# Residual block with masked attention product and NVFP4-quantised gated FFN: order of the first loads, the gate/up weight scale by TensorE, mask and attention weight inside the quantising passes

## Chip, cores and metric

One NeuronCore of one Trainium2 chip. The metric is the device time of one launch in microseconds (us), as the median of several runs.

## What is computed

x has 2 x 1024 rows of 512. It is normalised, and three things are added to it.

```python
xn = _layernorm(x, axis=-1)
x = x + attn(xn) + ffn(xn)
# attn
elem_mask = repeat(mask.reshape(16, 32, 16, 32).sum(axis=(1, 3)) > 0, 32, 32)
attn = einsum('bsk,nk->bsn', data, weight * elem_mask)         # 512 x 512
# ffn; nvfp4_qdq: tensor scale max|x|/(448*6), scale per 16 (max/6, clipped), 8 levels; last 128 columns kept
xq = nvfp4_qdq(x2[:, up_reorder_index], 128)
wg = nvfp4_qdq(w_gate[:, up_reorder_index], 128)               # 1376 x 512
wu = nvfp4_qdq(w_up[:, up_reorder_index], 128)
h = silu(xq @ wg.T) * (xq @ wu.T)
hq = nvfp4_qdq(h[:, down_reorder_index], 128)
out = hq @ nvfp4_qdq(w_down[:, down_reorder_index], 128).T * mlp_output_scale
out = out + x2 @ lr_A @ lr_B
```

The scale of a quantised tensor needs the largest magnitude of the whole tensor before its first element can be quantised.

## The kernel before, in words

The program is written by hand, engine by engine; each engine runs its list in order and waits on named semaphores. Rows are split into 16 tiles of 128 (t), gate and up weights into 22 tiles of 128 rows (j, in six groups of 4, 4, 4, 4, 3, 3: `WG`). Products use halves: each operand is a high and a low fp16 part, three matmuls per step (`three`, L587 to L591).

The front of the kernel, to which the change belongs, has three parts.

1. **First turns** (`FIRST`, L75). GpSimd gathers the weight rows (`load_w`, L462) in the order of `down_reorder_index`, SyncE loads x (`load_x`, L337), mask and attention weight (L345, L347). TensorE turns each 128 x 512 tile with four 128 x 128 transposes (`turn4`, L582) into one of four PSUM banks (`RING`). ScalarE copies turned weights out (`w_copy`, L1467), and SyncE stores them to DRAM by group (`store_w`, L360), from where GpSimd gathers them back in the order of `up_reorder_index` (`gather_w`, L453). VectorE takes the statistics of x (`stats`, L974), ScalarE normalises (`norm`, L1459), and each turned x tile is written as a high part by ScalarE (`norm_high`, L1463) and a low part by VectorE (`norm_low`, L1001). VectorE also takes the maxima of the weight groups (`w_max`, L1006) and of x (`x_max`, L1012), sums the mask (L1028), multiplies the attention weight by the block flags (L1036); TensorE adds the turned attention weight to the low-rank product in banks 1 to 4 (L654, called `w1` below), and VectorE takes its maximum (L1062).
2. **The weight scale.** Maxima over the 128 partitions are taken by GpSimd (`overall`, L444, an all-reduce per scalar, behind the gather of the first weight group in its queue), then VectorE works out `winv` (L1070 to L1076), for which ScalarE waits (L1513) before it scales rows of the gathered weights (`rows`, L1515).
3. **The passes.** `START` (L78) lists ten tiles: weight tiles 0 to 5, x tiles 0 and 1, weight tiles 6 and 7. Pass i of the loop (VectorE L1133, TensorE L734, ScalarE L1567) quantises tile i and takes the head (maxima, clip, inverse, scaled) of tile i + 1. A tile goes: TensorE turn, VectorE head, ScalarE `kept` (last 128 columns) and `magic` (L955, a square that rounds), VectorE `shifted`, `level`, `dequantised`, TensorE turn back, ScalarE high part (`high2`), VectorE low part (`low2`, L1100). Between these, the passes carry the second turns (`SECOND`, L76; two PSUM banks, 5 and 6), the norm halves of x8 to x15 (in passes 0 to 3), and the attention products of tiles 0 to 7 (`attn`, L635, twelve matmuls each, in passes 1 to 8; results by `attn_out`, L1480). `w1_low` (L1084) writes the low half of `w1` ahead of pass 0.

Behind the passes comes stage 1: `gate_up(0, 0, 0)` (L694), the first gate/up product of 24 matmuls, then `pair0`, in which TensorE makes two such products per step beside the quantising of more tiles. Stages for the other columns, for w_down, and for the down product follow; the change touches none of them.

The GpSimd list has the indirect gathers and the all-reduces in one queue, the SyncE list all plain loads and stores in one queue.

## Time and profile before

| | us |
|---|---|
| median of 3 runs | 550.27 |
| lowest, highest | 547.31, 551.69 |
| profiled execution | 553.52 |
| span of the profiled execution | 551.6 |

The span runs from the first to the last instruction of the core; the profiled execution's own time is 1.9 us longer. The page gives for each engine its busy time and its share of the span, then the span in forty slices of 13.8 us with a digit for the busy tenths of each. PEclk is the clock granted to TensorE: 1.00 is 2.4 GHz, 0.50 is 1.2 GHz, and a value between is a mean over both. Releasers in brackets are inferred. A timeline row stands for one or several equal instructions that follow each other; its duration runs from the first start to the last end.

### The profile page before, as it was taken

What the parts mean: (1) busy time and instruction counts of PE and PEld (TensorE: products, weight loads), DVE (VectorE), ACT (ScalarE), POOL (GpSimd) and SP (SyncE); (2) the same over time, 40 slices, a digit from 0 to 9 for tenths busy, and PEclk for the clock granted to TensorE, in tenths of its full rate; (3) what the DMA queues carried; (4) which work ended last, traced back from release to release, by engine and by line L of the source; (5) the groups of instructions that cost most, each with busy time, mean ns of one, the idle gap of its engine ahead of it and who ended that gap; (6) DMA issues with size and microseconds to landing.
All of it is one profiled execution on the core that took longest, in us unless ns stands there. A gap on an engine that the chain in (4) does not pass through costs nothing.

```text
span 551.6 us, 7436 instructions
## 1 busy us (share of the span) xinstructions
PE 482.3 (87%) x2574; PEld 266.2 (48%) x2574; DVE 399.5 (72%) x672; ACT 211.1 (38%) x365; POOL 142.1 (26%) x145
## 2 busy tenths in 40 slices
PE   4762488979999999999998979999985989999993
PEld 2561355535555554555444456666432434444441
DVE  2897889938888775677776588783786998999400
ACT  2744565734444443333322221322353434444300
POOL 6732600203333330000720000000124434434410
PEclk9986589979999999999999989999998899999997
DMA  8999864761111110122757000002586568977862
GB/s 260 375 406 365 270 211 153 246 227 38 38 39 38 58 57 1 64 90 78 222 105 219 11 10 1 1 1 77 116 128 91 107 108 143 139 130 122 138 115 38
DMA packets 82668, 69.45 MB, mean 126 GB/s; under 512 B 51665, under 2 KB 64977, under 8 KB 82609
## 3 DMA queue, kind: packets, MB, share of 16 engines
q1 hardware_dynamic: 72672, 40.00, 26.7%
q0 software_dynamic: 9968, 29.10, 22.1%
q8 instruction: 16, 0.26, 0.2%
q14 instruction: 12, 0.09, 0.1%
HBM read 35.33 MB, written 26.41 MB: 112 GB/s over the span
## 4 chain that ended last, share of the span: by engine, by line
PE 64%; DVE 12%; DMA 8%; issue 4%; SPq 4%; ACT 4%; POOL 2%; POOLq 0%; DVEq 0%; ACTq 0%
PE ps L589 19%; PE ps L591 18%; PE ps L590 18%; PE ps L580 8%; DMA RX<-RW 4%; SPq L356 2%; POOL RH L464 1%; SPq L422 1%; DMA RH<-in_L_ffn_w_up_dram,dix 1%; DVE amx L1015 1%; PE ps L685 1%; DMA out_dram<-qd 1%; SPq L365 1%; DMA gate_up_turned_dram<-RH 1%; DVE RW L1102 1%
## 5 line engine op out<-in xcount | busy, mean ns | idle before, releaser
L590 PE MATMUL ps<-RW,RX 128*128 128x512 f16 (+1 forms) x432 | 156.4, 362 | 0.0
L589 PE MATMUL ps<-RW,RX 128*128 128x512 f16 (+1 forms) x416 | 150.7, 362 | 2.2 <-DVE RW L1102 2.2
L591 PE MATMUL ps<-RW,RX 128*128 128x512 f16 (+1 forms) x416 | 150.1, 361 | 0.0
L589 PE MATMUL ps<-RD,RX 128*128 128x512 f16 x176 | 68.4, 389 | 12.4 <-DMA RX<-RW 9.8
L1164 DVE SCALAR_TENSOR_TENSOR RH<-ps,sc,RH 128x512 f32 (+2 forms) x48 | 32.6, 680 | 51.7 <-ACT RH L1594 51.7
L591 PE MATMUL ps<-RD,RX 128*128 128x512 f16 x176 | 68.5, 389 | 0.0
L590 PE MATMUL ps<-RD,RX 128*128 128x512 f16 x176 | 68.4, 389 | 0.0
L580 PE MATMUL ps<-ident,RH 128*128 128x128 f32 x272 | 45.9, 318 | 24.7 <-ACT RH L1518 16.1
L1594 ACT ACTIVATE RH<-ps,sc 128x512 f32<-128x512 f32 (+2 forms) x48 | 30.7, 640 | 89.4 <-PE ps L591 89.4
L590 PEld LDWEIGHTS ps<-RW,RX 128*128 128x128 f16 (+1 forms) x432 | 42.7, 99 | 39.4 <-issue 0.8
L591 PEld LDWEIGHTS ps<-RW,RX 128*128 128x128 f16 (+1 forms) x416 | 41.0, 99 | 41.4 <-issue 1.3
L589 PEld LDWEIGHTS ps<-RW,RX 128*128 128x128 f16 (+1 forms) x416 | 41.1, 99 | 39.6 <-issue 3.7
L580 PEld LDWEIGHTS ps<-ident,RH 128*128 128x128 f32 x272 | 37.3, 164 | 31.9 <-ACT RH L1518 13.2
L552 POOL TENSOR_TENSOR RW<-RW,hb 128x1248 f32<-128x1248 f32 x15 | 34.6, 2307 | 59.5 <-DVE RW L1372 52.0
L889 DVE TENSOR_REDUCE small<-ps 128x24 f32<-128x384 f32 (+1 forms) x42 | 26.7, 637 | 23.7 <-PE ps L685 21.8
L446 POOL PARTITION_ALL_REDUCE sc<-sc x7 | 2.5, 390 | 143.6 <-DVE sc L1339 106.3
L589 PEld LDWEIGHTS ps<-RD,RX 128*128 128x128 f16 x176 | 17.6, 100 | 38.8 <-issue 17.8
L1362 DVE SCALAR_TENSOR_TENSOR ps<-RH,RW 128x512 f32<-128x512 f32 (+1 forms) x48 | 30.4, 692 | 0.6
L1170 DVE TENSOR_REDUCE hb<-RH 128x32 f32<-128x512 f32 (+2 forms) x48 | 28.6, 623 | 0.3
L591 PEld LDWEIGHTS ps<-RD,RX 128*128 128x128 f16 x176 | 17.5, 100 | 21.7 <-issue 1.6
L590 PEld LDWEIGHTS ps<-RD,RX 128*128 128x128 f16 x176 | 17.6, 100 | 20.2 <-issue 1.9
L1368 DVE SCALAR_TENSOR_TENSOR ps<-RW,ps 128x1248 f32<-128x1248 bf16 (+2 forms) x18 | 23.6, 1311 | 1.4 <-ACT RW L1687 1.4
(161 smaller groups left out, 741.3 us busy)
## 6 DMA issues: line engine op xcount, KB each, us to landing
RH<-in_L_attn_data_dram SPq DMA_DIRECT2D x8, 512.0 KB, 10.0
x_turned_dram<-RX SPq DMA_DIRECT2D x16, 256.0 KB, 5.2
gate_up_turned_dram<-RH SPq DMA_DIRECT2D x3, 1024.0 KB, 11.6
out_dram<-qd POOLq DMA_DIRECT2D x12, 256.0 KB, 4.8
RD<-in_L_ffn_w_down_dram SPq DMA_DIRECT2D x1, 2752.0 KB, 10.8
w_down_turned_dram<-RH SPq DMA_DIRECT2D x10, 256.0 KB, 2.1
out_dram<-RH SPq DMA_DIRECT2D x8, 256.0 KB, 3.2
out_dram<-in_L_attn_data_dram POOLq DMA_DIRECT2D x2, 1024.0 KB, 10.5
```

Source lines behind the costliest of these rows:

```text
L356: sp.dma_start(xt_dram[g][k * P:(k + 1) * P, :].rearrange("p (t n) -> p t n", t=NT // NG), xt[:, g * NT // NG:(g + 1) * NT // NG, k, :, :] ...
L552: g.tensor_tensor(blocks(bq[t % 2][:, 0:QH]), blocks(ba[t % 2][:, 0:QH]), spread(hb[:, t, 0:NBH], NBH), ALU.mult).then_inc(QB.dq, 1)
L580: return nc.tensor.transpose(dst, src, ident[:, :])
L589: nc.tensor.matmul(dst, lh, rh, start=first, stop=False)
L590: nc.tensor.matmul(dst, lh, rl, start=False, stop=False)
L591: return nc.tensor.matmul(dst, ll, rh, start=False, stop=last)
L889: nc.vector.tensor_reduce(self.bmax, blocks(self.src), AX.X, ALU.max, apply_absolute_value=True).then_inc(self.Z.bmax, 1)
L1164: V.scalar_tensor_tensor(out=tile_of(hc[c], t), in0=ps[:, (3, 1, 1)[c] + 2 * p, 0:n], scalar=xu, in1=tile_of(hc[c], t), op0=ALU.mult, op1= ...
L1170: V.tensor_reduce(hb[:, bass.ds(t, 1), at // BLOCK:(at + n) // BLOCK].rearrange("p a b -> p (a b)"), blocks(tile_of(hc[c], t)), AX.X, ALU. ...
L1362: return V.scalar_tensor_tensor(out=blocks(pa[t % 2][:, at:at + n]), in0=blocks(part), scalar=LEVEL, in1=spread(rec[t % 3][:, b:b + n // B ...
L1368: return V.scalar_tensor_tensor(out=a, in0=bz[t % 2][:, cols], scalar=FLOOR, in1=a, op0=ALU.add, op1=ALU.add)
L1594: A.activation(tile_of(hc[c], t), ps[:, (2, 0, 0)[c] + 2 * p, 0:n], ACT.Silu, scale=xg).then_inc(h_silu, 1)
```

## The change

- SyncE: all of x is loaded first, behind x the two small index and scale loads in the middle; mask and attention weight are loaded behind the stores of the first two weight groups, into another buffer (the one of w_down, `RD`). Stores of x, weights and attention results are in another order.
- `FIRST` has weight tiles 8 to 11 between x3 and x4, and no mask; `SECOND` begins with weight tile 12. `SLOTS` says which second turns stand in which pass: none in pass 2, x8 to x15 in passes 3 to 6, weight tiles 16 to 21 in passes 7 to 9. They use one PSUM bank (6). Turned-back tiles use bank 5 instead of 1 (`BACK`). `AHEAD` says which attention products stand in which pass.
- The gate/up weight scale: VectorE reduces the six group maxima to two columns, TensorE turns these into one row (two matmuls), VectorE reduces the row, TensorE spreads the two values over the partitions with a row of ones, VectorE scales and inverts both at once. GpSimd's two all-reduces for it are gone; its first is now that of the output scale.
- VectorE: the statistics of x8 to x15 and their scale and shift are worked out before the weight scale. The mask sum stands behind the scale, mask flags and product behind the head of tile 0, the maximum of `w1` and `x_max(1)` in pass 0, its scale in pass 1, `w1_low` in pass 2.
- TensorE: the mask matmul stands between the first two start turns, the sum of `w1` in pass 0.
- ScalarE normalises x8 to x15 ahead of the passes; in a pass the second copy stands ahead of `kept` and `magic` of the next tile.

The core of the diff:

```diff
-    FIRST = [("w", j) for j in range(8)] + [("x", 0), ("mask", 0)] + [("x", t) for t in range(1, NT // 2)]
-    SECOND = [("w", j) for j in range(8, 16)] + [("x", t) for t in range(NT // 2, NT)] + [("w", j) for j in range(16, NW)]
+    FIRST = ([("w", j) for j in range(8)] + [("x", t) for t in range(4)] + [("w", j) for j in range(8, 12)] +
+             [("x", t) for t in range(4, NT // 2)])
+    SECOND = [("w", j) for j in range(12, 16)] + [("x", t) for t in range(NT // 2, NT)] + [("w", j) for j in range(16, NW)]
+    BACK = 5
+    SLOTS = [(0, 1), (2, 3), (), (4, 5), (6, 7), (8, 9), (10, 11), (12, 13), (14, 15), (16, 17)]
+    AHEAD = [(), (), (), (0,), (1,), (2,), (3,), (4, 5), (6,), (7,)]
...
+            pe.wait_ge(s_amax[3], 2)
+            for m in range(2):
+                h = nc.tensor.matmul(ps[0:1, 0, m * P:(m + 1) * P], w_parts[:, m:m + 1], ident[:, :], start=True,
+                                     stop=True)
+            h.then_inc(s_gmax[3], 1)
+            pe.wait_ge(s_amax[4], 1)
+            nc.tensor.matmul(ps[:, 0, 0:2], ones_row, w_row, start=True, stop=True).then_inc(s_gmax[4], 1)
...
+            v.wait_ge(s_gmax[3], 1)
+            V.tensor_reduce(w_row, ps[0:1, 0, 0:2 * P].rearrange("p (m n) -> p m n", m=2), AX.X,
+                            ALU.max).then_inc(s_amax[4], 1)
+            v.wait_ge(s_gmax[4], 1)
+            link(V.tensor_scalar(w_scale, ps[:, 0, 0:2], 1.0 / top, TINY, ALU.mult, ALU.max))
+            link(V.reciprocal(w_inverse, w_scale))
...
+                slots = SLOTS[i]
+                if slots:
+                    second_turn(slots[0])
                 if i == 0:
+                    w1_sum()
+                if i == 3:
                     pe.wait_ge(s_w1l, 1)
-                if 1 <= i <= EARLY:
-                    attn(i - 1, (i - 1) % 2)
+                for t in AHEAD[i]:
+                    attn(t, t % 2)
+                if slots:
+                    second_turn(slots[1])
                 start_turn_back(i)
```

What stands in a row on VectorE around the weight scale and the first tile, before (L1076 writes the inverse scale, L1015 is `x_max(1)`, L889 to L911 the head of tile 0, L1086 `w1_low`):

```order
L1065 TENSOR_REDUCE sc<-osc 128x1
L1070 TENSOR_SCALAR sc<-sc 128x1 x2
L1071 RECIPROCAL sc<-sc 128x1
L1072 RECIPROCAL sc<-sc 128x1
L1076 COPY winv<-sc 128x4 x4
...
L1081 TENSOR_SCALAR sc<-sc 128x1
L1015 TENSOR_REDUCE amx<-RH 128x1
L889 TENSOR_REDUCE small<-ps 128x24
L896 TENSOR_SCALAR small<-small 128x24
L901 RECIPROCAL small<-small 128x24
L911 SCALAR_TENSOR_TENSOR qa<-ps,small 128x384
L1086 SCALAR_TENSOR_TENSOR RW<-ps,sc,RW 128x2048
```

And now (L1070 reduces the turned row, L1078 writes the inverse scale, L1081 sums the mask, L907 to L929 are the head, L1086 and L1089 mask flags and product):

```order
L1068 TENSOR_REDUCE sc<-wmx 128x1 x2
L1070 TENSOR_REDUCE sc<-ps 1x2
L1075 TENSOR_SCALAR sc<-ps 128x2
L1076 RECIPROCAL sc<-sc 128x2
L1078 COPY winv<-sc 128x8 x2
L1078 COPY winv<-sc 128x6
L1081 TENSOR_REDUCE RW<-RD 128x64
L907 TENSOR_REDUCE small<-ps 128x24
...
L929 SCALAR_TENSOR_TENSOR qa<-ps,small 128x384
L1086 TENSOR_SCALAR RW<-ps 128x64
L1089 TENSOR_TENSOR RD<-RD,RW 128x2048
```

`x_max(1)` and `w1_low` have moved behind, into passes 0 and 2; the mask's three steps have come in around the first tile.

On ScalarE, passes 6 to 8 before (L1477 copies a second weight tile, L1523 and L1539 are high parts of weight and x, L1518 converts rows, L1529 and L958 are `kept` and `magic`, L1482 an attention result):

```order
L1477 ACTIVATE RH<-ps 128x4x128 x2
L1523 ACTIVATE RW<-ps 128x4x128
L1518 ACTIVATE RH<-RH,winv 128x512
L1529 ACTIVATE qd<-ps 128x128
L958 ACTIVATE qz<-qa 128x384
L1482 ACTIVATE RH<-ps,sc 128x512
L1539 ACTIVATE RX<-ps,sc 128x4x128
L1529 ACTIVATE qd<-ps 128x128
L958 ACTIVATE qz<-qa 128x384
L1482 ACTIVATE RH<-ps,sc 128x512
L1539 ACTIVATE RX<-ps,sc 128x4x128
L1518 ACTIVATE RH<-RH,winv 128x512
```

And passes 7 and 8 now (L1508 the copy of a second weight tile, L1571 the high part of x, L1550 row conversion, L1561 and L976 `kept` and `magic`, L1513 an attention result):

```order
L1508 ACTIVATE keep<-ps 128x4x128
L1571 ACTIVATE RX<-ps,sc 128x4x128
L1508 ACTIVATE keep<-ps 128x4x128
L1561 ACTIVATE qd<-ps 128x128
L976 ACTIVATE qz<-qa 128x384
L1513 ACTIVATE RH<-ps,sc 128x512 x2
L1508 ACTIVATE keep<-ps 128x4x128
L1571 ACTIVATE RX<-ps,sc 128x4x128
L1508 ACTIVATE RH<-ps 128x4x128
L1550 ACTIVATE RH<-RH,winv 128x512
L1561 ACTIVATE qd<-ps 128x128
L976 ACTIVATE qz<-qa 128x384
```

The copies of the last second weight tiles, in passes 4 to 6 before, now stand in passes 7 to 9, the later of each two between the high part and `kept`.

## Rows read from the trace of the kernel before

**Rows 1.** The page: busy time by engine, and TensorE's busy tenths in slices.

```profile
PE 482.3 (87%) x2574; PEld 266.2 (48%) x2574; DVE 399.5 (72%) x672; ACT 211.1 (38%) x365; POOL 142.1 (26%) x145
...
PE   4762488979999999999998979999985989999993
```

**Rows 2.** Stretches: us, busy PE, PEld, DVE, ACT, POOL (instructions), PEclk, DMA share, GB/s.

```profile
50.00:57.70 7.70, 0.00 (x0) 0.00 (x0) 4.45 (x23) 2.74 (x4) 2.33 (x5) 0.50 1.06 389
...
59.88:101.04 41.16, 32.50 (x187) 22.50 (x187) 36.41 (x80) 25.80 (x53) 5.77 (x7) 0.82 0.57 187
101.04:114.75 13.71, 9.37 (x60) 5.72 (x59) 12.16 (x31) 7.51 (x16) 4.11 (x4) 0.90 0.93 307
114.75:122.14 7.39, 7.38 (x27) 3.01 (x28) 0.83 (x2) 2.58 (x4) 0.84 (x1) 0.72 0.58 238
...
120.00:140.00 20.00, 20.00 (x121) 11.02 (x120) 14.65 (x33) 7.75 (x16) 5.50 (x6) 1.00 0.10 28
```

**Rows 3.** Timeline of VectorE, 14 to 60: start, duration, what, idle before.

```profile
22.43 2.28 DVE L1028 TENSOR_REDUCE RW<-RW 128x64 f32<-128x2048 int32 x1
...
49.51 2.28 DVE L1062 TENSOR_REDUCE sc<-ps 128x1 f32<-128x2048 f32 x1
...
55.60 0.15 DVE L1070 TENSOR_SCALAR sc<-sc 128x1 f32<-128x1 f32 x1 [2.62 <-POOL sc L446]
...
56.60 0.55 DVE L1076 COPY winv<-sc 128x4 f32<-128x4 f32 x6
...
57.69 2.28 DVE L1015 TENSOR_REDUCE amx<-RH 128x1 f32<-128x2048 f32 x1
59.88 0.55 DVE L889 TENSOR_REDUCE small<-ps 128x24 f32<-128x384 f32 x1
```

**Rows 4.** Timeline of POOL, 40 to 57, then two DMA issues with us to landing.

```profile
42.04 0.94 POOL L449 DMA_INDIRECT RH<-gate_up_turned_dram,uix  x1 [8.21 <-DMA gate_up_turned_dram<-RH]
...
45.77 0.93 POOL L449 DMA_INDIRECT RH<-gate_up_turned_dram,uix  x1 [0.30 <-issue]
55.19 1.36 POOL L446 PARTITION_ALL_REDUCE sc<-sc  x4 [8.49 <-issue]
...
gate_up_turned_dram<-RH SPq DMA_DIRECT2D x1, 1024.0 KB, 16.7
...
RH<-gate_up_turned_dram,uix POOLq DMA_INDIRECT x1, 7.6
```

**Rows 5.** Timeline: first row conversion, first turned tiles, then the attention weight's sum.

```profile
57.18 1.33 ACT L1518 ACTIVATE RH<-RH,winv 128x512 f32<-128x512 f32 x2 [2.01 <-DVE winv L1076]
...
57.95 1.97 PE L580 MATMUL ps<-ident,RH 128*128 128x128 f32 x8 [12.94 <-ACT RH L1518]
...
30.62 3.37 PE L654 MATMUL ps<-ident,RW 128*128 128x128 f32 x16
...
34.26 1.95 PE L654 MATMUL ps<-ident,RW 128*128 128x128 f32 x16
```

**Rows 6.** Stretches of TensorE, in which it only turned: us, busy, PEclk, DMA share, GB/s.

```profile
43.00:44.00 1.00, 1.00 (x7) 0.59 1.15 349
44.00:45.00 1.00, 0.97 (x7) 1.00 1.18 344
```

**Rows 7.** Timeline of the last passes and the start of `gate_up`.

```profile
98.82 1.09 ACT L1477 ACTIVATE RH<-ps 128x512 f32<-128x512 f32 x2 [0.62 <-PE ps L580]
...
102.08 0.60 PE L580 MATMUL ps<-ident,RH 128*128 128x128 f32 x4
102.52 0.38 PE L589 MATMUL ps<-RW,RX 128*128 128x512 f16 x1
...
105.11 0.60 PE L580 MATMUL ps<-ident,qd 128*128 128x128 f32 x4
...
112.60 0.56 DVE L889 TENSOR_REDUCE small<-ps 128x24 f32<-128x384 f32 x1 [1.41 <-PE ps L580]
...
114.75 0.59 PE L589 MATMUL ps<-RW,RX 128*128 128x512 f16 x1 [2.19 <-DVE RW L1102]
```

More of the change, by code:

```diff
@@ L351, in _ @@
                          allow_slow_non_contiguous=True).then_inc(s_small, 16)
+            for n in range(4, 8):
+                load_x(n)
             def store_x(g):
@@ L620, in first_turn @@
                     turn4(ring(n, j), w_raw[:, j, :]).then_inc(s_wT, 1)
-                elif n == "mask":
-                    pe.wait_ge(s_mask, 1)
-                    nc.tensor.matmul(ring(n, j)[:, 0:msum.shape[2]], ones32, msum[:, 0, :], start=True,
-                                     stop=True).then_inc(s_mb, 1)
                 else:
@@ L729, in start_turn_back, with w1_sum @@
                 n, t = START[i]
-                turn_back(QW if n == "w" else QT, t, qd[i % 2], 1)
+                turn_back(QW if n == "w" else QT, t, qd[i % 2], BACK)
+            def w1_sum():
+                pe.wait_ge(s_wm, 1)
+                for k in range(KT):
+                    for c in range(KT):
+                        m = nc.tensor.matmul(ps[:, 1 + k, c * P:(c + 1) * P], aw[:, c, k * P:(k + 1) * P],
+                                             ident[:, :], start=False, stop=(c == KT - 1))
+                    m.then_inc(s_w1f, 1)
             start_turn(0)
+            pe.wait_ge(s_mask, 1)
+            nc.tensor.matmul(ps[:, 7, 0:msum.shape[2]], ones32, msum[:, 0, :], start=True,
+                             stop=True).then_inc(s_mb, 1)
+            pe.wait_ge(s_mask, 2)
             start_turn(1)
@@ L1019, in _ @@
             nm = msum.shape[2]
-            for t in range(6):
+            for t in range(7):
                 stats(t)
-            stats(6)
             variance(0, stats(7))
@@ L1026, in _ @@
             w_max(1)
+            for t in range(8, 12):
+                stats(t)
+            norm_low(0)
+            norm_low(1)
+            for t in range(12, 15):
+                stats(t)
+            norm_low(2)
+            variance(1, stats(15))
+            w_max(2)
+            norm_low(3)
+            scale_and_shift(1)
+            norm_low(4)
+            norm_low(5)
+            w_max(3)
+            norm_low(6)
+            norm_low(7)
+            x_max(0)
+            v.wait_ge(s_small, 32)
+            V.tensor_reduce(aos, osc[:, :], AX.X, ALU.max, apply_absolute_value=True).then_inc(s_amax[2], 1)
+            w_max(4)
+            w_max(5)
+            v.wait_ge(s_wmax, 6)
+            halves = wmx[:, 0:6].rearrange("p (c m) -> p m c", m=2)
+            for m in range(2):
+                V.tensor_reduce(w_parts[:, m:m + 1], halves[:, m, :], AX.X, ALU.max).then_inc(s_amax[3], 1)
+            v.wait_ge(s_gmax[3], 1)
+            V.tensor_reduce(w_row, ps[0:1, 0, 0:2 * P].rearrange("p (m n) -> p m n", m=2), AX.X,
+                            ALU.max).then_inc(s_amax[4], 1)
+            top = TOP * LEVEL
+            v.wait_ge(s_gmax[4], 1)
+            link(V.tensor_scalar(w_scale, ps[:, 0, 0:2], 1.0 / top, TINY, ALU.mult, ALU.max))
+            link(V.reciprocal(w_inverse, w_scale))
+            for c in range(3):
+                V.tensor_copy(winv[:, CJ[c]:CJ[c] + 2 * CT[c]].rearrange("p (m n) -> p m n", m=2),
+                              w_inverse.unsqueeze(2).broadcast_to([P, 2, CT[c]])).then_inc(s_wsc, 1)
             v.wait_ge(s_mk, 16)
@@ new lines, in w1_max, with w1_scale @@
+            def w1_max():
+                v.wait_ge(s_w1f, KT)
+                V.tensor_reduce(aw1, w1p, AX.X, ALU.max, apply_absolute_value=True).then_inc(s_amax[1], 1)
+            def w1_scale():
+                v.wait_ge(s_gmax[1], 1)
+                link(V.tensor_scalar(gw1, gw1, 1e-30, None, ALU.max))
+                link(V.reciprocal(w1g, gw1))
+                link(V.tensor_scalar(w1g, w1g, W1_TOP, None, ALU.mult))
+                V.tensor_scalar(w1s, gw1, 1.0 / (W1_TOP * XS), None, ALU.mult).then_inc(s_w1s, 1)
@@ L1146, in _ @@
                     start_low(i - 1)
-                if i < 4:
-                    norm_low(8 + 2 * i)
-                    norm_low(9 + 2 * i)
+                if SLOTS[i]:
+                    second_low(SLOTS[i][1])
+                if i == 0:
+                    w1_max()
+                    x_max(1)
                 if i == 1:
+                    w1_scale()
                     x_max(2)
+                if i == 2:
+                    w1_low()
                 if i == 3:
@@ L1494, in _ @@
             for t in range(NT // 2):
+                if t == 4:
+                    for j in range(8, 12):
+                        w_copy(j)
                 norm_high(t)
@@ L1497, in _ @@
                     norm(t + 3)
-            for j in range(8, 16):
-                w_copy(j)
             root(1)
             act.wait_ge(s_norm, 2)
-            for t in range(NT // 2, NT // 2 + 3):
+            for t in range(NT // 2, NT):
                 norm(t)
@@ L1584, in _ @@
                 start_kept(i + 1)
[L1585 to L1586 removed]
+                if AHEAD[i]:
+                    act.wait_ge(s_xmx, 2)
+                for t in AHEAD[i]:
+                    attn_out(t)
             start_high(LAST)
```

199 lines of the change are left out of this document (76 added, 123 removed).

## The prediction

> **What bounds the kernel now.** I read the page first. TensorE is busy 87% of the span, and its line in the forty slices is full except near the front and near the end [rows 1]. So time can be won only where TensorE is not full, and the change lies in one such place: the first 122 us. I then cut that front into stretches. From 122 us to about 206 TensorE is saturated (20.00 of 20 us at full clock in 120 to 140), so a front that ends x us earlier or later moves everything behind it by x [rows 2]. What ends the front is the first gate/up product, `gate_up(0,0,0)`; it starts at 114.75 and its stretch lasts to 122.14. In 59.88 to 101.04 VectorE is busy 36.4 of 41.2 us and TensorE 32.5, the latter partly at the low clock [rows 2]: VectorE is the bound there, with 4.8 us of its own idle time.
>
> I call the ten steps over the start tiles passes 0 to 9. Three anchors in before: VectorE begins the first tile at 59.88 (L889, rows 3), pass 6 ends at 101.04 (rows 2), TensorE begins `gate_up` at 114.75 (rows 7). I work out the same three for the changed kernel.
>
> **Part 1: the start of quantising.** ScalarE turns the first weight tile at 57.18, right behind the copies of the scale at 56.60 [rows 3, 5]. These waited for POOL: the row maxima stood at 49.5 (next row on VectorE at 49.51), the all-reduce began at 55.19 although POOL's last gather had been issued at 45.77 [rows 3, 4]. The change replaces it by two 1-row matmuls, a reduction, one matmul, a scaling and a reciprocal. None of this chain is in the trace. From below: two matmul launches and four small VectorE rows of 0.15 us, 0.9 us. From above: every one of six hops with 0.4 us, 2.4 us. I take 1.8, in the middle since TensorE is at its low clock there (0.50 in 50 to 57.7, rows 2). VectorE itself gets to that point at nearly the same time as before: mask sum and mask product leave (2.28 us by L1028, and the product, over as many elements, taken as the same; rows 3), the second half's scale and shift (1.2, six small rows) come in front, and a new wait arises, since weight tiles 8 to 11 now stand between x3 and x4 on TensorE's and ScalarE's queues: about 2 us. I get 47.8 for the maxima and 49.6 for the scale, 7.6 earlier than 57.2. A second condition is the gather of the turned weights: issued 42.04 to 45.77, last one landing 7.6 later at 53.4 [rows 4]. It waits for the second store, which landed 16.7 us after its issue in a full DMA system. Mask and attention weight (2 MB) leave the queue ahead of it and 1 MB of x comes in front: 1 MB less, at 389 GB/s 2.7 us, at half of that 5.4 [rows 2, 4]. So the gather lands at 48.0 to 50.7. Both conditions meet near 49.6.
>
> The Trainium skill, GPSIMD Engine Reference, introduction, calls GpSimd "the correct choice for cross-partition reductions". Here one reduction takes 0.34 us (four in 1.36, rows 4), less than my 1.8 for the TensorE chain; by that rule alone this part would lose 1.1 us for two of them. The trace speaks otherwise, as the operation began 5.7 us after its input.
>
> Then the mask sum (2.2) stands between scale and first tile: VectorE begins it at 49.9 and the tile at 52.2, against 59.88: **-7.7 us**. It also covers ScalarE's conversion and the turn at the low clock (57.18 to 58.9 before, rows 5), so nothing else is late there.
>
> **Part 2: what was moved into the passes.** Up to pass 6 VectorE now has more: mask flags and product 2.5, maximum of the attention weight 2.2, `x_max(1)` 2.2 (before at 57.69, ahead of the tile), its scale 0.7: **+7.6 us**. The norm halves of x8 to x15 were in passes 0 to 3 and are in 3 to 6, no difference. So the earlier start is spent. Waits: `w1_sum` (16 two-pass matmuls: 3.9 us at the high clock by 2 x 1.95, 6.7 at the low by 2 x 3.37, rows 5) stands on TensorE behind two tiles of pass 0, and VectorE wants its result at 58.9 (52.2, first tile 1.6, mask 2.5, pass 0's seven operations 2.6). TensorE comes to it at 57.1, so it ends between 61.0 and 63.8; I take 62.3, a wait of 3.4, as the clock may rise under way. In pass 3 attention product 0 can start only after `w1_low`, and x9's turn stands behind it: 1.1. (`w1_low` ends at 56.3 + 10.4 + 6.2 + 5.5 = 78.4, passes 0 to 2.) Small ones 0.3. Together 4.8, what the old passes had. Pass 6 then ends at 52.2 + 41.2 + 7.6 = 101.0, **no later and no earlier than now**.
>
> **Part 3: the last three passes.** Before, from 101.04 to `gate_up` were 13.7 us, with two attention products left. Now four are left, and six weight tiles (16 to 21) have to be turned and copied there. One product takes 2.6 us (102.52 to 105.11), a tile 0.44 (102.08 to 102.52) on TensorE and 0.55 on ScalarE (1.09 for two) [rows 7]. Pass 7: tile 16 to 101.4, products 4 and 5 to 106.6, tile 17 to 107.0, its copy to 107.6. On ScalarE that copy stands ahead of the kept columns and the square of the pass, ready at 108.3; VectorE, which needs the square, has stood since 104.5: 3.8 us. Pass 8: tile 18, product 6 from 109.05 (waits for the result of product 4) to 111.6, tile 19, its copy to 112.7, row conversion 0.6, the square at 114.0; VectorE waits 1.9. Pass 9: product 7 to 115.75, tile 21, the copies before the high part, turn back at 117.3, turn of the next tile to 117.8. From VectorE's maxima of that tile to `gate_up` it was 2.15 us (112.60 to 114.75, rows 7), so `gate_up` starts at 119.9: 18.9 instead of 13.7, **+5.2 us**. TensorE alone needs 4 x 2.6 + 12 x 0.44 = 15.7 us and the last 2.15, so less than 17.8 is not to be had; if pass 7's hold repeats fully in pass 9 it is 21.
>
> **Part 4: the clock.** `gate_up(0,0,0)` took 7.39 us with a mean grant of 0.72, after TensorE had been idle for 2.19 us [rows 2, 7]. Now TensorE is dense until 117.8; at the high clock 24 products take 5.2 (two times 2.6): **-2.2 us**; bounds -2.2 and 0.
>
> Everything else I cost at nothing. POOL's first all-reduce is now that of the output scale, which nothing needs before the third stage; POOL's gathers of x stand behind the attention maximum (about 65) and are first used in pass 4 (about 84); w_down is asked for some 9 us later, but turned only in the second stage; on SP the stores wait for work that is done earlier than the next in the queue.
>
> **Sum:** -7.7 + 7.6 + 0 + 5.2 - 2.2 = +2.9, with rounding +3. The profiled execution was 553.52 us (span 551.6 and 1.9 around it), the median of the runs 550.27, 3.25 less. The same +3 on the median gives 553.3.
>
> **The rivals.**
> *A, forecast: start gain spent, tail pays, 553.3.* For it: VectorE is busy 36.4 of 41.2 us in the passes, and TensorE's 15.7 us in the tail stand against 12.2 of VectorE [rows 2]. Against: it rests on queue orders that leave little slack, walked.
>
> *B, the early start is kept.* If the waits of part 2 (4.8) vanish, as when TensorE's clock rises before `w1_sum`, and the tail takes its least, 17.8: -7.7 + 7.6 - 4.8 + 4.1 - 2.2 = -3.0, with the chain of part 1 at its lower bound -3.9: 546.4 to 547.3; a little less and it is more than 1% faster (below 544.8). For it: VectorE's 4.8 us of idle in the passes are there to be taken, and the 2.62 it waited for POOL go anyway [rows 2, 3]. Against: the tail is TensorE's own work.
>
> *C, the passes run at the low clock (slower).* TensorE will be nearly empty ahead of pass 0, as it was in 50 to 57.7, and sparse in passes 0 to 2, so `w1_sum` may run wholly at the low clock (+1.6) and product 0 too (5.2 instead of 3.7, +1.5), and the clock falls again before `gate_up` (+2.2): +8.3 in all, 558.6; with the first two alone 556.4. It decides from the point at which VectorE waits over 5 us for `w1_sum`. For it: 0.50 in 50 to 57.7 with the engine empty. Against: turns alone raised the clock from 0.59 to 1.00 within 43 to 45 [rows 6]. The Trainium skill, TensorE: Matmul & The Clock Gate, Part 4: PE-mode transpose, states that the high clock does not engage for transposes; by that rule C would hold in passes 0 to 2 and the sum be +6. Rows 6, where only transposes ran, do not agree, so I leave it little.
>
> *D, the scale comes early but the gather does not.* If POOL's gather lands at 53.4 as before, the first tile begins at 55.2 rather than 52.2: +3, in all 556.3. Against: 1 MB less ahead of the store.
>
> **How the numbers follow.** Chances: A 0.55, B 0.25, C 0.12, D 0.08. Differences of 1% (5.5 us) are about what a measurement of this kernel tells from none. Of A 0.11 lies over +1% by its own spread (549.5 to 557), of B 0.11 under -1%, of C and D 0.13 over. So faster 0.11, same 0.65, slower 0.24. The range reaches into B and C: 546.5 to 558.
>
> **What would show it.** Right: first weight conversion at 49 to 51, end of pass 6 near 101, in pass 7 a VectorE wait of 3 to 4 us for ScalarE's square, `gate_up` at 118 to 121, its stretch 5 to 5.5 us at the high clock. Wrong: a first conversion after 53 (D), `w1_sum` over 6 us (C), pass 6 ending before 98 or `gate_up` before 116 (B), or a change behind 210 us, for which I see no reason.

## The result

The changed kernel is slower: median 560.09 us of 4 runs against 550.98 us for the kernel before, ratio 1.0165 with a 95% interval of 1.012 to 1.021, so by 1.2 to 2.1%. The profiled execution took 561.05 us against 553.52, so 7.5 us more. The forecast of 553.3 missed, and so did its range, which ended at 558.

### Where the profiled 7.5 us came from

The page of the changed kernel: TensorE's busy time, span and slices stand against [rows 1]. Busy time is 1.1 us more, in a span that is 7.6 us longer; the difference is waiting.

```profile
span 559.2 us, 7448 instructions
...
PE 483.4 (86%) x2580; PEld 267.7 (48%) x2580; DVE 399.0 (71%) x668; ACT 210.7 (38%) x365; POOL 140.5 (25%) x144
...
PE   5832758979999999999998979999986889999993
```

VectorE's timeline of the changed kernel, for [rows 3]. L1010 belongs to `scale_and_shift` of x8 to x15, L1068 are the row maxima of the scale, L1078 the copies of its inverse, L907 the head of a tile, L1094 the maximum of `w1`, L939 the first step behind the square.

```profile
38.88 0.20 DVE L1010 RECIPROCAL rs<-rs 128x8 f32<-128x8 f32 x1 [4.98 <-ACT rs L1488]
...
50.33 0.22 DVE L1068 TENSOR_REDUCE sc<-wmx 128x1 f32<-128x3 f32 x2
51.75 0.41 DVE L1070 TENSOR_REDUCE sc<-ps 1x2 f32<-1x256 f32 x1 [1.20 <-PE ps L654]
52.83 0.16 DVE L1075 TENSOR_SCALAR sc<-ps 128x2 f32<-128x2 f32 x1 [0.68 <-PE ps L658]
...
53.23 0.32 DVE L1078 COPY winv<-sc 128x8 f32<-128x8 f32 x3
53.45 2.28 DVE L1081 TENSOR_REDUCE RW<-RD 128x64 f32<-128x2048 int32 x1
55.65 0.55 DVE L907 TENSOR_REDUCE small<-ps 128x24 f32<-128x384 f32 x1
...
64.74 2.29 DVE L1094 TENSOR_REDUCE sc<-ps 128x1 f32<-128x2048 f32 x1 [2.34 <-PE ps L736]
...
112.52 0.56 DVE L939 SCALAR_TENSOR_TENSOR qa<-qz,qa 128x384 f32<-128x384 bf16 x1 [3.80 <-ACT qz L976]
118.23 0.56 DVE L939 SCALAR_TENSOR_TENSOR qa<-qz,qa 128x384 f32<-128x384 bf16 x1 [2.28 <-ACT qz L976]
122.44 0.56 DVE L907 TENSOR_REDUCE small<-ps 128x24 f32<-128x384 f32 x1 [1.25 <-PE ps L588]
```

The first tile begins at 55.65, only 4.2 us earlier than before's 59.88. The first row is a wait that the prediction had put at about 2 us and for another reason: VectorE stands 4.98 us for a square root of ScalarE (L1488).

The stretches from the first tile to the end of pass 6, from there to `gate_up`, and `gate_up` itself, against [rows 2]; columns as there.

```profile
55.65:104.86 49.21, 34.98 (x202) 25.62 (x202) 43.73 (x88) 22.38 (x45) 10.80 (x12) 0.80 0.45 147
104.86:124.44 19.58, 16.13 (x99) 9.50 (x98) 12.14 (x30) 10.68 (x22) 1.90 (x2) 1.00 0.66 216
124.44:129.60 5.16, 5.16 (x24) 2.35 (x25) 0.99 (x3) 2.58 (x4) 0.84 (x1) 1.00 1.02 348
```

Against before: start 59.88 to 55.65, -4.2; passes 41.16 to 49.21, +8.1; tail 13.71 to 19.58, +5.9; `gate_up` 7.39 to 5.16 at full clock, -2.2. Together +7.5. Behind it nothing changes until the third stage. A wait that both kernels have there, 3.33 us for VectorE, stands in before and after at

```profile
320.23 2.57 PE L580 MATMUL ps<-ident,RD 128*128 128x128 f32 x11 [3.33 <-DVE RD L1289]
```

```profile
327.88 2.61 PE L588 MATMUL ps<-ident,RD 128*128 128x128 f32 x11 [3.33 <-DVE RD L1320]
```

that is, 7.65 us apart. I call this place the **late anchor**. From it to the end the profiled executions of all kernels of this study take between 224.7 and 233.6 us, in no order that the edits explain (231.4 before, 231.3 after), though none touches that part. So a mechanism is read at the anchors and only a whole kernel by its ratio. Of the 9.1 us between the medians, 7.65 are traced.

One view shows the whole difference at once: VectorE's waits up to `gate_up`, grouped by what ended them (us in total, times, longest), first before (0 to 115 us), then the changed kernel (0 to 125 us).

```profile
DVE RW L977 <- DMA RH<-in_L_attn_data_dram: 10.2, 4, 7.4
DVE RW L1102 <- ACT RW L1523: 3.8, 3, 2.4
DVE sc L1070 <- POOL sc L446: 2.9, 2, 2.6
```

```profile
DVE RW L995 <- DMA RH<-in_L_attn_data_dram: 9.8, 3, 7.1
DVE qa L939 <- ACT qz L976: 6.1, 2, 3.8
DVE rs L1010 <- ACT rs L1488: 5.0, 1, 5.0
DVE RX L1021 <- ACT RX L1496: 3.5, 6, 1.0
DVE sc L1094 <- PE ps L736: 2.3, 1, 2.3
```

The two lists in full sum to 20.7 and 30.7 us. VectorE's busy time up to `gate_up` is the same in both, about 92.6 us (80.4 to the end of pass 6, 12.1 behind it). The change takes no work from VectorE and moves none behind `gate_up`, so `gate_up`'s 9.7 us are ten more of waiting: the 2.9 for POOL and the 3.8 for L1523 went, and longer ones came.

### The profile page after: what moved, and what is told of

Its sections match the earlier page's. It is cut to its first block, busy times and chain, and to the rows that moved or that the text cites. A ratio compares the mean times of both kernels' runs of the same rounds, so it can differ in the third digit from the quotient of the medians.

```text
span 559.2 us, 7448 instructions
## 1 busy us (share of the span) xinstructions
PE 483.4 (86%) x2580; PEld 267.7 (48%) x2580; DVE 399.0 (71%) x668; ACT 210.7 (38%) x365; POOL 140.5 (25%) x144
## 4 chain that ended last, share of the span: by engine, by line
PE 67%; DVE 13%; DMA 7%; issue 5%; ACT 3%; POOL 2%; SPq 1%; POOLq 0%; ACTq 0%
PE ps L597 19%; PE ps L598 19%; PE ps L599 19%; PE ps L588 9%; DMA RX<-RW 4%; DVE amx L1033 2%; DVE wmx L1027 1%; SPq L431 1%; PE ps L685 1%; POOL RH L474 1%; DVE RX L1021 1%; DMA RH<-in_L_ffn_w_up_dram,dix 1%; DMA out_dram<-qd 1%; ACT RX L1496 1%; PE ps L736 1%
## 5 line engine op out<-in xcount | busy, mean ns | idle before, releaser
L588 PE MATMUL ps<-ident,RH 128*128 128x128 f32 x272 | 47.4, 319 | 14.6 <-DVE RX L1021 7.0
L907 DVE TENSOR_REDUCE small<-ps 128x24 f32<-128x384 f32 (+1 forms) x42 | 26.8, 637 | 21.4 <-PE ps L685 19.6
L588 PE MATMUL ps<-ident,qd 128*128 128x128 f32 x120 | 19.8, 291 | 10.0 <-DVE RW L1121 10.0
## 6 DMA issues: line engine op xcount, KB each, us to landing
gate_up_turned_dram<-RH SPq DMA_DIRECT2D x3, 1024.0 KB, 12.1
```

Of the source, the lines that this page charges most:

```text
L588: return nc.tensor.transpose(dst, src, ident[:, :])
L907: nc.vector.tensor_reduce(self.bmax, blocks(self.src), AX.X, ALU.max, apply_absolute_value=True).then_inc(self.Z.bmax, 1)
```

## The experiments

"After" is the changed kernel, with the result above. All others were timed in 3 to 5 rounds, each beside before (medians 551.3 to 552.2). The ratio is not the quotient of the two medians: a_kept's medians alone would give 1.0148, b_warm's 0.9929. "First tile", `gate_up` and late anchor are from one profiled execution each, in us. Kernels with the same work ahead of the scale differ there too: its maxima stand at 49.90 to 52.29 in after, a_slots, a_kept, a_pool and a_nomask. So a difference of one or two us between two anchors shows nothing by itself, and the stretches between anchors are compared where possible.

| kernel | median | ratio to before | first tile | `gate_up` | late anchor |
|---|---|---|---|---|---|
| before | 551.3 to 552.2 | 1 | 59.88 | 114.75 | 320.23 |
| after | 560.09 | 1.0165 [1.012, 1.021] | 55.65 | 124.44 | 327.88 |
| a_root | 556.57 | 1.0081 [1.0045, 1.0117] | 53.08 | 122.25 | 325.69 |
| a_fill | 558.5 | 1.0115 [1.005, 1.018] | 53.66 | 124.12 | 327.57 |
| a_pool | 558.4 | 1.0111 [1.0046, 1.0176] | 55.07 | 123.61 | 327.06 |
| a_nomask | 560.49 | 1.0155 [1.0114, 1.0196] | 57.32 | 128.00 | 331.44 |
| a_kept | 560.04 | 1.0101 [1.0044, 1.0158] | 56.18 | 123.66 | 327.09 |
| a_slots | 565.3 | 1.0219 [1.0158, 1.028] | 55.22 | 125.98 | 332.01 |
| a_w1 | 557.26 | 1.0107 [1.0067, 1.0147] | 52.64 | 118.57 | 323.69 |
| a_all | 556.96 | 1.013 [1.0073, 1.0187] | 53.65 | 118.21 | 321.65 |
| b_pe | 550.7 | 0.9976 [0.9946, 1.0007] | 58.56 | 114.31 | 319.82 |
| b_warm | 547.94 | 0.9892 [0.984, 0.9945] | 56.90 | 111.97 | 318.36 |
| b_warm2 | 548.99 | 0.9949 [0.9912, 0.9986] | 58.74 | 114.50 | 320.00 |
| b_first | 550.42 | 0.9962 [0.9914, 1.001] | 56.59 | 112.23 | 317.96 |

### The start: the square root that stands behind copies

**a_root** puts the square root ahead of the copies of weight tiles 8 to 11, which the change brought in front of it on ScalarE.

```diff
                 if t == 4:
+                    root(1)
                     for j in range(8, 12):
                         w_copy(j)
...
-            root(1)
             act.wait_ge(s_norm, 2)
```

> The changed kernel with ScalarE's second square root (root(1)) moved ahead of its copies of weight tiles 8 to 11. In the changed kernel VectorE waited 4.98 us for it (L1010 at 38.88, released by ScalarE's square root at 38.64, which stood behind ten copies and high parts). Theory 1, the wait is one of queue order and is what my prediction missed: it falls to under 1 us, VectorE begins the first start tile near 52 instead of 55.65 and gate_up near 121 instead of 124.44, the total is 3 to 4 us lower than the changed kernel's (561.05 profiled). Rival: VectorE would have waited for the norm halves of x4 to x7 right behind it anyway (TensorE turns weight tiles 8 to 11 ahead of them), so the wait only changes its name and the total falls by less than 1.5 us.

ScalarE in the changed kernel, then in a_root, with VectorE's answer (L1508 is the copy of a weight tile, L1496 a high part, L1488 the square root, L1021 a low part):

```profile
35.11 0.49 ACT L1508 ACTIVATE keep<-ps 128x384 f32<-128x384 f32 x1 [4.05 <-PE ps L588]
...
37.16 1.59 ACT L1496 ACTIVATE RX<-ps 128x512 f16<-128x512 f32 x3
38.64 0.21 ACT L1488 ACTIVATE rs<-rs 128x8 f32<-128x8 f32 x1
```

```profile
31.45 0.21 ACT L1488 ACTIVATE rs<-rs 128x8 f32<-128x8 f32 x1 [2.87 <-DVE rs L1005]
...
36.89 0.69 DVE L1021 SCALAR_TENSOR_TENSOR RX<-ps,RX 128x512 f16<-128x512 f32 x1 [1.58 <-ACT RX L1496]
...
47.76 0.22 DVE L1068 TENSOR_REDUCE sc<-wmx 128x1 f32<-128x3 f32 x2
...
53.08 0.55 DVE L907 TENSOR_REDUCE small<-ps 128x24 f32<-128x384 f32 x1
```

The input of the root was ready at 31; ScalarE came to it at 38.64, since a copy ahead of it waited 4.05 us for TensorE's turn. In a_root the 4.98 us wait is gone. Waits of 1.58 and 0.49 for the next two high parts take part of its place, and the maxima stand at 47.76 instead of 50.33. The other two kernels with the early root, a_w1 and a_all, have them at 47.33 and 47.00, below all five that have it late. 2.2 us are left at `gate_up` and at the late anchor; the medians, from different rounds, are 3.5 us apart.

**a_fill** leaves the root where it is and moves one of VectorE's maxima (2.27 us) into the wait.

```diff
             norm_low(3)
+            w_max(3)
             scale_and_shift(1)
...
-            w_max(3)
```

> The kernel after with one VectorE maximum (2.27 us, the fourth of the weights' six) put ahead of the second scale_and_shift, into the 4.98 us wait for ScalarE's square root. Theory (VectorE has the same 80.4 to 80.6 us of work up to the end of pass 6 in before, after, b_warm and a_root, so what counts is its idle time before that): idle time 2.2 us less, first gate_up matmul near 122.2 instead of 124.44, total 2 us under after. Rival (the first tile is set by the gather or by ScalarE's norm_high, not by VectorE's order): first gate_up matmul within 0.5 us of 124.4, total that of after.

The wait fell from 4.98 to 2.75 and the first tile came 2.0 us earlier, but `gate_up` only 0.3. The rival's number came out, though not for its reason, as the first tile did move. The gain went in the passes: VectorE's wait for `w1_sum` grew from 2.34 to 3.30, that for a high part in pass 3 from 0.86 to 1.38, one in pass 5 from 1.02 to 1.37. The 0.96 of the first is the length of `w1_sum` itself, which was granted less clock (a mean of 0.71 against 0.89); in the changed kernel, then in a_fill:

```profile
60.55 4.16 PE L736 MATMUL ps<-ident,RD 128*128 128x128 f32 x32
```

```profile
58.56 5.12 PE L736 MATMUL ps<-ident,RD 128*128 128x128 f32 x32
```

The stretch from the first tile to the end of pass 6 goes with it in every kernel that leaves its order alone: 48.60 us at a `w1_sum` of 3.82 (a_pool), 49.21 at 4.16 (after), 49.26 at 4.18 (a_kept), 49.58 at 4.36 (a_root), 50.87 at 5.12 (a_fill). So part of what a_fill lost there is granted clock; why it was lower is open. Whether the rest comes from ScalarE, which gets its scale and shift no sooner than before, is not shown.

### The scale: by TensorE or by POOL

**b_warm** is before with one all-reduce that nobody needs, of a column of the identity, in POOL's idle time behind the last load. **a_pool** is the changed kernel with the scale's two maxima on POOL again, behind the all-reduce of the output scale. **b_pe** is before with the TensorE chain alone.

```diff
             for j in range(NW):
                 load_w(j)
+            g.partition_all_reduce(warm, ident[:, 0:1], P, RMAX).then_inc(s_pool, 1)
```

```diff
             overall(2, aos, gos)
+            pool.wait_ge(s_amax[3], 2)
+            for m in range(2):
+                g.partition_all_reduce(sc[:, 50 + m:51 + m], w_parts[:, m:m + 1], P, RMAX).then_inc(s_gmax[4], 1)
```

> The kernel before with one more all-reduce over partitions on POOL, of a column of the identity into an unused scalar, behind the last gather of weight rows (about 34 us), where POOL is idle until 42. Theory 1: the first all-reduce of a program pays something once (it began 5.7 us after its input, 8.49 after POOL's last gather; in the changed kernel the first, now of another scalar, again began 6.63 us after the last gather, while its successors began at once). Then the scale's all-reduce begins at 49.7 instead of 55.19, the row conversion waits for the gather alone and starts at 53.5 instead of 57.18, and the total is 3 to 4 us lower than before. Rival: the wait belongs to the gathers ahead of it (their descriptors or their data have to be through), then the scale's all-reduce still begins at about 55 and the total stays within 1 us of before.

> The changed kernel with the two all-reduces on POOL in place of the TensorE chain, behind the all-reduce of the output scale, which stays POOL's first. The TensorE chain took 2.73 us from the maxima (50.50) to the copies of the inverse (53.23). Theory 1 (the first all-reduce of the program pays once, later ones 0.35 to 0.4 us each): POOL begins them at once, the copies come 1.2 us after the maxima, 1.5 us earlier than by TensorE, and the total is 0 to 2 us below the changed kernel's. Rival (each all-reduce behind gathers waits for them): copies at 56 or later, the total 3 us or more above.

> The kernel before with the TensorE chain for the scale and nothing else of the change. Theory: this part of the change by itself removes the wait for POOL as the extra early all-reduce did (scale at 53.6 there): copies at 53 to 55, row conversion near 55, total 2 to 4 us below before; so the loss of the whole change comes from what was moved, not from this part. Rival: TensorE's hops behind VectorE's queue cost as much as the wait they replace, and the total is within 1 us of before.

POOL in the changed kernel, where the first all-reduce is one that nobody waits for; then in b_warm, then in a_pool:

```profile
42.23 0.94 POOL L459 DMA_INDIRECT RH<-gate_up_turned_dram,uix  x1 [0.30 <-issue]
49.80 0.38 POOL L456 PARTITION_ALL_REDUCE sc<-sc  x1 [6.63 <-issue]
```

```profile
40.24 0.38 POOL L473 PARTITION_ALL_REDUCE sc<-ident  x1 [6.73 <-issue]
...
49.55 0.68 POOL L448 PARTITION_ALL_REDUCE sc<-sc  x2 [2.72 <-DVE sc L1062]
```

```profile
50.47 0.38 POOL L456 PARTITION_ALL_REDUCE sc<-sc  x1 [6.84 <-issue]
51.53 0.68 POOL L489 PARTITION_ALL_REDUCE sc<-sc  x2 [0.69 <-DVE sc L1064]
...
52.65 0.32 DVE L1071 COPY winv<-sc 128x8 f32<-128x8 f32 x3
```

This program's first all-reduce starts 6.2 to 8.5 us after POOL's instruction before it, with no releaser, whatever it reduces and although its input may be long there. It pays once; what the time is spent on, and why before takes the longest of all (8.49), is open. In b_warm the two of the scale start at 49.55, right behind the maxima at 49.29, and take 0.68 us; they are behind a gather too, so the gather is not what costs. `gate_up` comes 2.8 us earlier than in before, and the kernel is 1.1% faster (0.5 to 1.6%). In a_pool the inverse scale is copied 1.44 us after the maxima begin (51.21 to 52.65), by TensorE it was 2.90 (50.33 to 53.23). So the prediction's rule from the Trainium skill (GPSIMD Engine Reference, introduction), that GpSimd is the choice for reductions over partitions, holds here by the trace for every all-reduce but the first.

b_pe alone is within its interval of no change: its inverse scale came at 54.92 against 56.60, but the tile only 1.3 us earlier and `gate_up` 0.4. From the maxima to the inverse scale it took 4.29 us, as in b_warm (4.27) and against 7.22 in before, so its chain takes away as much of the wait; but the maxima themselves stood 1.3 us later than in before. Behind the scale the next wait is on ScalarE, in b_pe and then in b_warm (L1472 and L1463 normalise three tiles, L1530 and L1521 are the row conversion):

```profile
54.52 2.22 ACT L1472 ACTIVATE RH<-RH,rs 128x512 f32<-128x512 f32 x3 [5.34 <-DVE rs L1010]
56.65 1.32 ACT L1530 ACTIVATE RH<-RH,winv 128x512 f32<-128x512 f32 x2
```

```profile
52.86 2.22 ACT L1463 ACTIVATE RH<-RH,rs 128x512 f32<-128x512 f32 x3 [5.01 <-DVE rs L1001]
54.98 1.32 ACT L1521 ACTIVATE RH<-RH,winv 128x512 f32<-128x512 f32 x2
```

The conversion no longer waits for the scale but for these norms, whose scale and shift stand behind the maximum of `w1` on VectorE.

**b_first** adds nothing and only moves the output scale's own all-reduce to where b_warm has the extra one:

```diff
             for j in range(NW):
                 load_w(j)
+            overall(2, aos, gos)
...
-            overall(2, aos, gos)
```

> The kernel before with nothing added: the maximum over the output scales (0.15 us on VectorE) goes ahead of the third norm_low, and its all-reduce on POOL, the fourth before, goes ahead of the weight gathers, into POOL's idle time. Theory (the first all-reduce of a program pays 6.4 to 6.8 us once, whatever it reduces): its row stands in the 20s or 30s with a long idle before it, the scale's two all-reduces start within 0.3 us of the maxima and take 0.34 each, the copies of the scale come 3 us earlier than before, ratio 0.985 to 0.995 as in b_warm. Rival (in b_warm it was chance, or the cost stands before the first all-reduce after a gather): ratio 1.0 within 0.3%, the scale's first all-reduce again 6 us or more behind the last gather.

Its trace shows b_warm's picture: first all-reduce at 40.31 with 6.30 of idle time before it, the scale's two at 49.25, late anchor 2.3 us earlier than before. The timed ratio, 0.9962 [0.9914, 1.001], does not exclude no change. **b_warm2** is b_warm with the second `scale_and_shift` ahead of the maximum over w1:

```diff
+            scale_and_shift(1)
             v.wait_ge(s_w1f, KT)
             V.tensor_reduce(aw1, w1p, AX.X, ALU.max, apply_absolute_value=True).then_inc(s_amax[1], 1)
-            scale_and_shift(1)
```

> The kernel before with the extra all-reduce in POOL's idle time, and the second scale_and_shift ahead of the maximum over w1 (2.28 us) on VectorE. By the theory that VectorE's work up to pass 6 sets the time, the order of the two changes nothing: as b_warm, some 3 to 5 us under before, ratio 0.99 to 0.995. Rival (ScalarE's norm_high, which starts 5.0 us after its predecessor in b_warm, is what the first tile waits for): 1.5 us less than b_warm, ratio 0.987.

0.9949 [0.9912, 0.9986]: no gain over b_warm, as the theory had it; from the maxima to the inverse scale it is 4.3 us in both, and to the first tile 7.6 in both. Its profiled execution was the longest of its twelve (553.94) and had the maxima 1.9 us later (51.14), so its anchors, which look like before's, say nothing of the edit. Both versions with the extra all-reduce beat before. By how much, 0.5 or 1.1%, the runs leave open.

### The passes and the tail

**a_nomask** leaves out the mask: no sum over the mask, no product with the attention weight except for one block, so the attention branch is computed unmasked. VectorE has 4.2 us less work in the front.

```diff
-            V.tensor_reduce(msum[:, 0, :], mk.bitcast(I32).rearrange("p (b j) -> p b j", j=MASK_BLOCK), AX.X,
-                            ALU.add).then_inc(s_mask, 1)
+            V.memset(msum[:, 0, :], 1.0).then_inc(s_mask, 1)
```

> The changed kernel without the mask sum (a constant instead) and with the mask product on the first block alone, so 4.5 us less of VectorE between the scale and pass 0; the attention weight is not masked. Theory: between the scale and the end of pass 6 VectorE is the bound, so pass 6 ends 4 to 4.5 us earlier than 104.86, and gate_up and the total follow by the same. Rival 1: the first tile is ready for VectorE only 1.4 us after the scale (row conversion 53.43, turned 55.3), so of the mask sum's 2.2 only 0.5 are paid and the whole gives 2.5 to 3. Rival 2: the passes are bound by ScalarE or TensorE, and the total falls by less than 1.5.

No gain: 560.49. VectorE's busy time up to the end of pass 6 fell from 80.4 to 76.2 us, and waits took its place:

```profile
57.32 0.56 DVE L907 TENSOR_REDUCE small<-ps 128x24 f32<-128x384 f32 x1 [1.75 <-PE ps L588]
60.36 0.56 DVE L907 TENSOR_REDUCE small<-ps 128x24 f32<-128x384 f32 x1 [0.98 <-PE ps L588]
67.52 2.29 DVE L1094 TENSOR_REDUCE sc<-ps 128x1 f32<-128x2048 f32 x1 [4.46 <-PE ps L736]
```

The mask work had covered TensorE's first turns and `w1_sum`. Its front also ran 2 us late (VectorE's wait for the root was 5.36 and ended at 40.88), so its anchors are not compared; but the passes themselves took 51.1 us (49.2 in the changed kernel) and the median did not fall. 1.1 us of that is again `w1_sum`, which took 5.26 at a mean clock of 0.69. So the passes are not bound by VectorE alone, as the prediction had assumed.

**a_slots** moves the second turns one pass forward, from pass 2 on, so that the tail has none of the last pair. **a_w1** takes a_root and puts the w1 stages one pass earlier, so that one attention product stands in each of passes 2 to 9. **a_kept** puts the second copy of passes 7 to 9 behind `kept` and `magic` on ScalarE.

```diff
-    SLOTS = [(0, 1), (2, 3), (), (4, 5), (6, 7), (8, 9), (10, 11), (12, 13), (14, 15), (16, 17)]
+    SLOTS = [(0, 1), (2, 3), (4, 5), (6, 7), (8, 9), (10, 11), (12, 13), (14, 15), (16, 17), ()]
```

```diff
-    AHEAD = [(), (), (), (0,), (1,), (2,), (3,), (4, 5), (6,), (7,)]
+    AHEAD = [(), (), (0,), (1,), (2,), (3,), (4,), (5,), (6,), (7,)]
```

```diff
-                if SLOTS[i]:
+                late = i >= 7
+                if SLOTS[i] and not late:
                     second_copy(SLOTS[i][1])
...
                 start_kept(i + 1)
+                if SLOTS[i] and late:
+                    second_copy(SLOTS[i][1])
```

> The changed kernel with the second turns moved one pass earlier from pass 2 on (no gap in pass 2, none in pass 9). Theory: the tail from the end of pass 6 to gate_up is long because six weight tiles and four attention products stand in three passes; with two tiles fewer, and none between attention product 7 and the last turn back, the tail falls from 19.6 to 16.5 to 18, the total by 2 to 3 us. Rival: VectorE carries the same work in sum, and what leaves the tail is added in pass 2, where VectorE is the bound: the total moves by less than 1 us.

> The changed kernel with the early square root of a_root and the attention weight's scale in pass 0 and its low half (w1_low) in pass 1 instead of 2, so that the attention products stand one to a pass in passes 2 to 9 instead of 3 to 9 with two in pass 7. Theory: the tail is bound by TensorE's row of four products and twelve tiles (moving ScalarE's copy alone gave 0.8 us); with one product moved into the empty pass 2 the tail from pass 6 to gate_up falls by 2 to 3 us, from 19.6 to 16.6 to 17.6, and the total 2 to 3 us below a_root's. Rival: pass 1 now waits for the weight scale's all-reduce and ScalarE's 2 us high half, and the gain of the tail is lost there.

> The changed kernel with ScalarE's copy of the later second weight tile put behind kept and magic in passes 7 to 9. Theory 1: the 3.80 and 2.28 us for which VectorE waits for the square in passes 7 and 8 are gone, but TensorE's own row of work (four attention products, twelve tiles, 15.7 us) is next, so gate_up comes only 1 to 2 us earlier. Rival: the order on ScalarE is the bound of the tail, and gate_up comes 4 to 6 us earlier. Rival 2: TensorE waits for the copy of the weight tile, now later by 0.8, and nothing is won.

a_slots went the other way: pass 2 took 7.1 us (75.72 to 82.78) against 5.5, and the tail 21.3 (104.72 to 125.98) against 19.6. TensorE stood 1.94 us before the last turn back (0.59 in the changed kernel) and the same 2.04 before `gate_up`, which then began at the low clock (first row 0.59 us against 0.38). That expectation fell.

a_kept cut the tail from 19.6 to 18.2 us (105.44 to 123.66); in after, a_root, a_fill and a_nomask it is 19.58 or 19.59, so this is no chance. The waits of 3.80 and 2.28 for the square are gone from VectorE, but others stand there:

```profile
114.74 0.75 DVE L1133 SCALAR_TENSOR_TENSOR RX<-ps,sc,RX 128x512 f16<-128x512 f32 x1 [3.26 <-ACT RX L1571]
```

It waits for the high part of an x tile, which on ScalarE now stands behind a copy that itself waited 3.00 us for TensorE, busy with products 4 and 5. So TensorE's row of turns and products is next in line, and the order on ScalarE was worth 1.4 us and not 3.8.

a_w1 cut it to 17.0 (101.59 to 118.57), as expected, and its `gate_up` is 3.7 us earlier than a_root's; at the late anchor 2.0 are left. The windows of a_w1 behind its start of `gate_up` show where the rest went:

```profile
118.57:120.00 1.43, 1.43 (x6) 0.64 (x7) 0.98 (x3) 0.28 (x2) 0.75 (x1) 0.85 1.01 311
120.00:122.00 2.00, 2.00 (x6) 0.75 (x5) 0.00 (x0) 1.98 (x3) 0.09 (x1) 0.50 1.00 305
```

The granted clock is 0.50 from 120 to 122, while TensorE is fully busy; a matmul takes 0.63 us there and 0.38 ahead of it. TensorE had been idle 2.04 us just before `gate_up` in a_w1 and in the changed kernel alike, and in both it was equally sparse in the microseconds ahead of that (busy 1.41 of 2 us, then 0.53 of 2.57 or 0.40 of 2.44). a_all, below, has a_w1's order of products and again the 2.04 us (without the 0.59 us of idle time ahead of the last turn back), and its clock did not fall: from `gate_up` to the late anchor it takes 203.4 us like the changed kernel, where a_w1 takes 205.1. The changed kernel did not lose them either, so these 1.7 us need not belong to the edit; what made the clock fall in the one is open. The median, 557.26, is no better than a_root's 556.57.

**a_all** puts a_root, a_w1, a_kept and a_pool together.

> The kernel after with four repairs together: the square root early, the w1 stages one pass earlier, the second copy behind the kept tile in passes 7 to 9, the scale's maxima by two all-reduces on POOL behind the first one. If the four gains add (at the first gate_up 2.2, 3.7, 0.8 and 0.8 us under after): first gate_up matmul near 117, stage behind it at a lower clock for 2 us as in a_w1, so 6 us under after and level with before (550 to 554). Rival (they are the same idle time counted twice): no better than a_w1, gate_up at 118.6 and a total of 557.

`gate_up` stands at 118.21, 0.4 us before a_w1's, and the median is 557, so the gains do not add, as the rival said. For one of them the trace shows why:

```profile
49.75 0.38 POOL L456 PARTITION_ALL_REDUCE sc<-sc  x1 [6.55 <-issue]
50.04 0.75 POOL L489 PARTITION_ALL_REDUCE sc<-sc  x2
```

```profile
50.83 0.17 DVE L1068 TENSOR_SCALAR sc<-sc 128x2 f32<-128x2 f32 x1 [3.61 <-POOL sc L489]
```

With the maxima as early as in a_root, the first all-reduce is not through: it starts at 49.75, 6.5 us behind the last gather, though the maxima stand at 47.00. VectorE waits 3.61 us for POOL and the first tile comes at 53.65, later than with the TensorE chain in a_root (53.08) and a_w1 (52.64). In the changed kernel the first use and the scale collide again as soon as the start is repaired. The late anchor, 321.65, is 6.2 us earlier than in the changed kernel, yet the median is 556.96. The profiled execution was the fastest of its five (548.16, the others 555.0 to 559.1), so the anchor of one execution is not proof of the kernel. No repair of the changed kernel reached before: every interval begins above 1, the lowest at 1.0044.

## Why the prediction was wrong

The step that failed is **part 1, the start, -7.7 us**; it measured -4.2. Its working said that VectorE reaches the maxima at 47.8, with a wait of "about 2 us" because weight tiles 8 to 11 stand between x3 and x4. The true wait was 4.98, and the maxima stood at 50.33. I had placed VectorE's second `scale_and_shift` by VectorE's own list, without asking what it waits for: the square root on ScalarE, which the change leaves behind the new copies. a_root shows it: with the root ahead of them the maxima stand at 47.76, as predicted, and the waits for high parts that remain, 1.58 and 0.49, are the "about 2 us". That the number agrees within 0.1 is luck, as three kernels with the early root spread over 0.8. The rest is the **chain**: taken as 1.8 from the maxima to the scale, measured 2.90. 2.5 and 1.1 make up the 3.5 by which the first tile was late. Rival D gave a first conversion after 53, and it was 53.4, but its reason, the gather, was not at work: the last gather was issued at 42.23, 3.5 earlier than before, and the conversion waited for the scale, in the changed kernel and then in a_root:

```profile
53.43 1.34 ACT L1550 ACTIVATE RH<-RH,winv 128x512 f32<-128x512 f32 x2 [7.52 <-DVE winv L1078]
```

```profile
50.86 1.33 ACT L1550 ACTIVATE RH<-RH,winv 128x512 f32<-128x512 f32 x2 [5.81 <-DVE winv L1078]
```

The prediction also took the 5.7 us between the maxima and POOL's all-reduce for what that way of reducing costs. b_warm shows that only the first one costs it: an extra all-reduce alone removes it, without the chain and without anything moved.

Part 2, moved VectorE work +7.6 with the same waits, measured +8.05: 7.3 of work (43.73 busy against 36.41) and 0.7 of waits. The size was near, the reasoning partly wrong. a_nomask takes 4.2 us of that work away and the passes get no shorter, a_fill reaches them 2.0 us earlier and they give 1.7 back, 0.96 of it to a longer `w1_sum`. So VectorE is not the only bound there; the waits name TensorE's turns and `w1_sum`, whose length goes with the clock, as the other. How much each carries was not separated. The wait for `w1_sum` was 2.34 (3.4 predicted), that of pass 3 0.86 (1.1), and the small ones, put at 0.3, were 1.9 for high parts in passes 5 and 6.

Part 3, the tail +5.2, measured +5.9. Its hold in pass 7 was 3.8 us and measured 3.80; pass 8 was 1.9 and measured 2.28; pass 9 had 1.25 for TensorE that the prediction had not listed. The hold was not worth its length, though: a_kept removes it and the tail is 1.4 us shorter.

Part 4, the clock -2.2, measured -2.2: `gate_up` took 5.16 us at a grant of 1.00. Rival C did not come: the wait for `w1_sum` stayed under its 5 us. That nothing changes behind 210 us is borne out at the late anchor, which stands 7.65 us later where the end of `gate_up` stood 7.46 later.

The sum was -7.7 + 7.6 + 5.2 - 2.2 = +2.9. It was -4.2 + 8.05 + 5.9 - 2.2 = +7.5, of whose 4.6 us of miss 3.5 lie in the start. a_root takes back only 2.2 of these at `gate_up`, since its passes take 49.6 instead of 49.2. Open is why the medians differ by 9.1 us where the traces show 7.65, and what makes the part behind the late anchor vary by 9 us from one profiled execution to another.

## What to carry to other kernels

When an edit inserts work in one engine's list, look for small instructions behind it that another engine waits for: a 0.2 us square root held VectorE for 5 us here. Before replacing a slow operation, find out whether it is slow or only its first use is; one use in idle time may be the cheaper repair. When a fix moves one anchor and the next one takes the gain back, compare the granted clock of the stretch between them before blaming the fix. Add up an engine's waits by releaser before and after: where busy time is equal, a change that removes one wait and makes three is seen in a single view.

## What the runs showed of the hardware

- The first all-reduce of this program on POOL starts 6.2 to 8.5 us after POOL's instruction before it (6.22 in a_fill, 6.30 in b_first, 6.63 in the changed kernel, 6.73 in b_warm, 7.91 in b_pe, 8.49 in before); later ones take 0.34 to 0.38 us each and start within 0.3 us of their input where POOL is free.
- The largest value over 128 partitions of two columns, from the row maxima to the copied inverse, took 1.44 us by two later all-reduces (a_pool) and 2.90 by TensorE and VectorE (after).
- TensorE's granted clock can fall to 0.50 inside a dense stretch (a_w1, 120 to 122 us) and rise again without a gap. The changed kernel, as sparse ahead of its own dense stretch and idle for the same 2.04 us, kept 1.00 there.
- The same 16 products of `w1_sum` took 3.82 us in a_pool and 5.26 in a_nomask, by the clock granted to them (a mean of 0.69 in the latter).
